# First layer of the 128-row expert tiles in wide products, with the sum on VectorE, and a gate in five operations

**Profile.** One profiled execution on the slowest core, in us unless ns is written; L12 is line 12 of the kernel. 1 busy time (PEld: TensorE's weight loads), 2 busy tenths in 40 slices (PEclk: granted clock), 3 DMA queues, 4 the chain that ended last, 5 costly groups with the idle time before them and its releaser, 6 DMA issues.

```text
span 617.7 us, 15795 instructions
## 1 busy us (share of the span) xinstructions
PE 538.5 (87%) x4374; PEld 457.1 (74%) x4375; DVE 406.8 (66%) x1454; ACT 276.5 (45%) x628; POOL 245.7 (40%) x208
## 2 busy tenths in 40 slices
PE   5987787898844099999999999999999999999993
PEld 4764655676534078888888888888888888888782
DVE  2576989988998557386756667565656565655562
ACT  3548665765654144225343444443434352534342
POOL 2001378778788604333233333332333233333332
PEclk7679778768755579999999999999999999999998
DMA  9455436564542232633545444343333434333322
GB/s 256 136 177 171 137 129 207 187 206 137 179 138 85 88 104 75 75 44 53 95 66 92 83 60 60 43 58 44 53 51 45 58 43 60 44 43 35 54 28 27
DMA packets 78089, 57.50 MB, mean 93 GB/s; under 512 B 51346, under 2 KB 71699, under 8 KB 77907
## 3 DMA queue, kind: packets, MB, share of 16 engines
q1 hardware_dynamic: 63698, 38.37, 24.3%
q0 software_dynamic: 13296, 17.83, 17.4%
q10 hardware_dynamic: 1058, 0.85, 0.7%
HBM read 23.18 MB, written 24.55 MB: 77 GB/s over the span
## 4 chain that ended last, share of the span: by engine, by line
PE 57%; DVE 12%; POOL 11%; issue 7%; DMA 7%; ACT 3%; SPq 1%; DVEq 0%; ACTq 0%; POOLq 0%
PE banks L795 26%; PE banks L811 24%; POOL queues L560 5%; DMA out<-xT,token 5%; DVE stats L1104 3%; POOL rs L551 2%; POOL rsT L568 2%; DVE w_low L1194 2%; PE banks L634 2%; PE banks L706 1%; DMA uw<-up_b 1%; PE banks L694 1%; PE banks L714 1%; PE banks L674 1%; POOL rs L549 1%
## 5 line engine op out<-in xcount | busy, mean ns | idle before, releaser
L591 POOL DMA_INDIRECT out<-xT,token x71 | 116.5, 1641 | 246.7 <-DMA out<-xT,token 143.8
L795 PE MATMUL banks<-nb,w_high 128*128 128x256 f16 (+1 forms) x1248 | 197.9, 266 | 17.6 <-DMA nb<-queues 17.2
L811 PE MATMUL banks<-w_high,stage 128*128 x1136 | 188.3, 273 | 1.5 <-DVE stage L1411 0.7
L795 PE MATMUL banks<-nb,w_low 128*128 128x256 f16 (+1 forms) x624 | 163.7, 265 | 0.0
L811 PE MATMUL banks<-w_low,stage 128*128 x568 | 154.8, 273 | 0.0
L795 PEld LDWEIGHTS banks<-nb,w_high 128*128 x1248 | 115.2, 99 | 36.4 <-issue 18.5
L976 ACT ACTIVATE xb<-banks,feat 128x256 f32<-128x256 f32 (+1 forms) x312 | 117.9, 459 | 34.1 <-PE banks L795 25.2
L811 PEld LDWEIGHTS banks<-w_high,stage 128*128 128x128 f16 x1136 | 110.0, 98 | 16.4 <-issue 3.7
L992 ACT ACTIVATE xT<-act,gate 128x256 f32<-128x256 f32 x71 | 32.6, 501 | 194.9 <-DVE act L1442 187.5
L1411 DVE TENSOR_TENSOR stage<-xb,stage 128x512 f16<-128x512 f32 (+1 forms) x156 | 100.9, 647 | 5.4
L560 POOL DMA_INDIRECT queues<-h_rows,slot x64 | 72.5, 1133 | 42.0 <-DVE slot L1253 24.5
(11 more groups left out here) (183 smaller groups left out, 575.8 us busy)
## 6 DMA issues: line engine op xcount, KB each, us to landing
stage<-expert_w SPq DMA_DIRECT2D x32, 512.0 KB, 4.7
xb<-x SPq DMA_DIRECT2D x8, 512.0 KB, 7.4
out<-rb SPq DMA_DIRECT2D x8, 512.0 KB, 3.2
queues<-pad_row SPq DMA_DIRECT2D x9, 260.0 KB, 2.8
out<-xT,token POOLq DMA_INDIRECT x71, 3.9
queues<-h_rows,slot POOLq DMA_INDIRECT x64, 2.8
rb<-exp_b SPq DMA_DIRECT2D x1, 1024.0 KB, 6.2
nb<-queues SPq DMA_TRANSPOSE x39, 3.3
```

The lines of the kernel that those rows point to most:

```text
L591: nc.gpsimd.indirect_dma_start(out=out, out_offset=bass.IndirectOffsetOnAxis(ap=token[:, i.par, s:s + 1], axis=0), in_=yg[:, i.par, s, :], ...
L795: last = nc.tensor.matmul(ps_in(i, c), w[:, at], features(i)[:, v, k, :], start=(n == 0), stop=(n == 3 * DC - 1))
L811: last = nc.tensor.matmul(ps_out(i.par)[:, s, :], v[:, i.par, c, s * P:(s + 1) * P], w[:, at], start=(n == 0), stop=(n == 3 * FC - 1))
```

**Old kernel.**

- median of 3 runs: 620.65 us (619.59 to 621.27)
- profiled execution: time, span: 619.65 us, 617.7 us
- busy over the span: TensorE, VectorE, ScalarE, GpSimd: 87%, 66%, 45%, 40%
- 430 to 550 us (tiles of 256 rows): TensorE, VectorE busy: 120.00, 72.50 us of 120
- 550 to 580 us (128-row tiles begin): TensorE, VectorE busy: 29.63, 14.99 us of 30
- 580 to 617.7 us: TensorE, VectorE busy: 26.78, 19.61 us of 37.7
- granted TensorE clock, 430 to 580 us and 580 to 617.7 us: 1.00 and 0.93
- last three output transfers issued at: 600.63, 605.20, 609.62 us

**Computes.**

```python
probs = jax.nn.softmax(h_flat @ router_w, axis=-1)
gates, idx = jax.lax.top_k(probs, TOPK)
gates = gates / gates.sum(-1, keepdims=True)
combine = jnp.zeros((N, E), h_flat.dtype).at[jnp.arange(N)[:, None], idx].add(gates)
hid = jax.nn.relu(jnp.einsum('nd,edf->nef', h_flat, exp_w1) + exp_b1)
eout = jnp.einsum('nef,efd->ned', hid, exp_w2) + exp_b2
y = jnp.einsum('ned,ne->nd', eout, combine)
return x + y.reshape(x.shape)
```

**Modification.** In the tiles of 128 rows the first layer's high weights are multiplied with high and low rows together in one product of 256 columns, which lands in two halves of a place of 256 columns in PSUM ("main" and "rest"). The low weights meet the high rows in "main". ScalarE takes only "rest", scaled and with the bias, without Relu; VectorE adds scaled "main" to it, takes the maximum with zero into the high part, and the maximum less the high part into the low one. The first layer of such a tile waits for the splits of the tile before it. In all tiles the gate is computed as max(is_first, ratio) / (1 + ratio).

```diff
+                def half_layer_in(i, first=False):
+                    e = expert(i, load=True)
+                    pe.wait_ge(features_loaded[i.par], (i.half + 1) * 16)
+                    for c in range(FC):
+                        if c % 2 == 0:
+                            pe.wait_ge(hid_ready if first else split_low, (i.g - 1) * PAIRS + c // 2 + 1)
+                        at = [bass.ds(e * (DC * FF) + (k * FF + c * P), P) for k in range(DC)]
+                        both = [features(i)[:, :, k, :] for k in range(DC)]
+                        nc.tensor.matmul(ps_both(c), w_high[:, at[0]], both[0], start=True, stop=False)
+                        for k in range(DC):
+                            nc.tensor.matmul(ps_main(i, c), w_low[:, at[k]], both[k][:, 0], start=False, stop=False)
+                        last = nc.tensor.matmul(ps_both(c), w_high[:, at[1]], both[1], start=False, stop=True)
+                        if c % 2 == 1:
+                            last.then_inc(in_done, 1)
...
-                        last = nc.scalar.activation(hid[:, c, 0:i.rows], ps_in(i, c), ACT.Relu,
+                        whole = i.sub == SUB
+                        last = nc.scalar.activation(hid[:, c, 0:i.rows], ps_in(i, c) if whole else ps_rest(i, c),
+                                                    ACT.Relu if whole else ACT.Identity,
                                                     scale=1.0 / WSCALE, bias=feat[:, bass.ds(e * FC + (B1 + c), 1)])
...
+                def half_split(i, pair):
+                    n = i.g * PAIRS + pair + 1
+                    m = (i.g - WHOLE) * PAIRS + pair + 1
+                    dve.wait_ge(hid_ready, n)
+                    wait(dve, out_done, i.g - 1)
+                    s = slice(pair * 2, pair * 2 + 2)
+                    main = banks[:, pair, :].rearrange("p (c v s) -> p c v s", c=2, v=2)[:, :, 0]
+                    pre = hid[:, s, 0:P]
+                    V.scalar_tensor_tensor(pre, main, 1.0 / WSCALE, pre, ALU.mult, ALU.add).then_inc(joined, 1)
+                    dve.wait_ge(joined, m)
+                    V.tensor_scalar(hid_high[:, i.par, s, 0:P], pre, 0.0, None, ALU.max).then_inc(split_high, 1)
+                    dve.wait_ge(split_high, n)
+                    V.scalar_tensor_tensor(hid_low[:, i.par, s, 0:P], pre, 0.0, hid_high[:, i.par, s, 0:P], ALU.max,
+                                           ALU.subtract).then_inc(split_low, 1)
...
-                    V.tensor_scalar(is_first[:, n], field(i, ROW_FIRST, F32), tile_expert_f[:, bass.ds(i.g, 1)], None,
-                                    ALU.is_equal).then_inc(meta_taken, 1)
+                    V.scalar_tensor_tensor(share[:, n], field(i, ROW_FIRST, F32), tile_expert_f[:, bass.ds(i.g, 1)],
+                                           ratio[:, n], ALU.is_equal, ALU.max).then_inc(meta_taken, 1)
                     V.tensor_scalar(norm[:, n], ratio[:, n], 1.0, None, ALU.add).then_inc(gate_step, 1)
-                    dve.wait_ge(gate_step, i.g * 4 + 1)
+                    dve.wait_ge(gate_step, i.g * 2 + 1)
                     V.reciprocal(norm[:, n], norm[:, n]).then_inc(gate_step, 1)
-                    dve.wait_ge(gate_step, i.g * 4 + 2)
-                    V.tensor_tensor(second[:, n], norm[:, n], ratio[:, n], ALU.mult).then_inc(gate_step, 1)
-                    dve.wait_ge(gate_step, i.g * 4 + 3)
-                    V.tensor_tensor(norm[:, n], norm[:, n], second[:, n], ALU.subtract).then_inc(gate_step, 1)
-                    dve.wait_ge(gate_step, i.g * 4 + 4)
+                    dve.wait_ge(gate_step, i.g * 2 + 2)
                     dve.wait_ge(meta_taken, i.g + 1)
-                    V.tensor_tensor(norm[:, n], norm[:, n], is_first[:, n], ALU.mult).then_inc(norm_ready, 1)
-                    dve.wait_ge(norm_ready, i.g + 1)
-                    V.tensor_tensor(gate[:, i.par, n], norm[:, n], second[:, n], ALU.add).then_inc(gate_ready, 1)
+                    V.tensor_tensor(gate[:, i.par, n], norm[:, n], share[:, n], ALU.mult).then_inc(gate_ready, 1)
```

More of the change, by code:

```diff
@@ L222, in program @@
         norm = sb("norm", [P, SUB])
-        second = sb("second", [P, SUB])
-        is_first = sb("is_first", [P, SUB])
+        share = sb("share", [P, SUB])
         table = w_low[0:NONE_ROW + 1, 16 * CHUNK:24 * CHUNK].bitcast(F32)
@@ L375, in program @@
         fields_loaded = [sem("fields_loaded0"), sem("fields_loaded1")]
-        in_done, hid_ready, split_high, split_low, out_done, y_ready = (
-            sem(n) for n in ("in_done", "hid_ready", "split_high", "split_low",
+        in_done, hid_ready, joined, split_high, split_low, out_done, y_ready = (
+            sem(n) for n in ("in_done", "hid_ready", "joined", "split_high", "split_low",
                              "out_done", "y_ready"))
-        ratio_ready, meta_taken, gate_step, norm_ready, gate_ready, gated, added = (
-            sem(n) for n in ("ratio_ready", "meta_taken", "gate_step", "norm_ready", "gate_ready",
-                             "gated", "added"))
+        ratio_ready, meta_taken, gate_step, gate_ready, gated, added = (
+            sem(n) for n in ("ratio_ready", "meta_taken", "gate_step", "gate_ready", "gated", "added"))
         PAIRS = FC // 2
@@ L399, in ps_in, with ps_main, ps_rest, ps_both @@
             return banks[:, c // 2, (c % 2) * SLOTS:(c % 2) * SLOTS + i.rows]
+        def ps_main(i, c):
+            return banks[:, c // 2, (c % 2) * SLOTS:(c % 2) * SLOTS + P]
+        def ps_rest(i, c):
+            return banks[:, c // 2, (c % 2) * SLOTS + P:(c % 2 + 1) * SLOTS]
+        def ps_both(c):
+            return banks[:, c // 2, (c % 2) * SLOTS:(c % 2 + 1) * SLOTS].rearrange("p (v s) -> p v s", v=2)
         def features(i):
@@ L839, in _ @@
                         layer_out(Tile(h, c - 1))
-                layer_in(half_tile(WHOLE // 2, 0))
+                half_layer_in(half_tile(WHOLE // 2, 0), first=True)
                 layer_out(Tile(WHOLE // 2, -1))
-                layer_in(half_tile(WHOLE // 2, 1))
+                half_layer_in(half_tile(WHOLE // 2, 1))
                 layer_out(half_tile(WHOLE // 2, 0))
@@ L845, in _ @@
                     for c in (0, 1):
-                        layer_in(half_tile(h, c))
+                        half_layer_in(half_tile(h, c))
                         layer_out(half_tile(h, c - 1))
                 layer_out(half_tile(TILES // 2, -1))
-                layer_in(half_tile(TILES // 2, 0))
+                half_layer_in(half_tile(TILES // 2, 0))
                 layer_out(half_tile(TILES // 2, 0))
@@ L1447, in splits @@
                     for pair in range(PAIRS):
-                        split(i, pair)
+                        if i.sub == SUB:
+                            split(i, pair)
+                        else:
+                            half_split(i, pair)
                 for k in range(4):
```

**Predicted.** The seven 128-row tiles at the end decide, through VectorE's and ScalarE's loop growing from 5.7 to about 7.1 us. Four longer turns, less 0.4 us gate and 0.9 us slack, gave 620.65 + 4.5 = 625 us, range 621 to 628.5.

**Effect.** Slower: a run takes 0.82% more time than it did.

| | before | after |
|---|---|---|
| median of 10 runs each | 621.48 us (619.59 to 622.98) | 626.77 us (623.15 to 627.92) |
| profiled execution: time, span | 619.65, 617.7 us | 626.65, 624.8 us |
| 430 to 550 us: TensorE, VectorE busy of 120 us | 120.00, 72.50 us | 120.00, 66.30 us |
| first 128-row tile's first product to the issue of the last output transfer | 54.24 us | 61.02 us |

The ratio of after to before is 1.0082, 95% interval 1.0063 to 1.0101: slower by 3.9 to 6.3 us. The two profiled executions lie 7.1 us apart in span, more than the medians, because that of before is one of the fast ones of its kind. So the time difference is taken from the ratio, and the traces serve to see where it arises.

What follows compares the result with a forecast made beforehand.

Steps and rivals of the forecast that it cites:

- The main cause: In 128-row tiles an added VectorE operation on PSUM makes a pair 1.13 us, 1.8 us more a tile; loop 7.1 to 7.5.
- Nothing catches up: After the output-transfer wait at 576.96 us, the 5.7 us loop had caught up under TensorE's 7.1; the longer loop would not.
- 1.0 us less for TensorE in each 128-row tile: First layer of 128-row tiles: 16 wide and 16 narrow products make 3.3 us instead of 4.35; turn could be 6.1 us.
- The strongest way to the other side: Splits hide behind TensorE, a pair under 0.8 us, TensorE keeps 1.0 us on the last four tiles: 617 us; faster 0.11.
- the first layer's wait for the splits: In 128-row tiles the first layer now also waits for the previous tile's splits, not only ScalarE; no time given.
- A miscount: the gate: Gate loses two small operations in each of 39 tiles: nothing in the 256-row tiles, 0.4 us back at the end.
- four turns longer by 1.4 us each: From the transfer wait at 576.96 us, four turns run at about 7.1 instead of 5.7 us.
- slack before TensorE: In the last four turns, about 0.9 us of the added time was slack already, so the third-last scatter leaves 4.5 us later.

**Why the prediction was right, and where it was not.**

The kernel became slower, by 0.82% (0.63 to 1.01): 626.77 us against 621.48. Forecast were 625 us and a slower kernel, with a range from 621 to 628.5. The main cause was forecast as it came; two terms of the sum and one step on TensorE were not.

**The main cause: one more VectorE operation in each pair of a 128-row tile.** It was forecast that a pair would cost 1.13 us instead of 0.67, so that the loop of VectorE's splits, its output bias, ScalarE's gate multiply and the next activation would take 7.1 to 7.5 us instead of 5.7. That held: a pair took 1.12 us and the output biases came 7.3 to 7.5 us apart, where they had come 5.3 to 6.0 us apart. With that operation alone added to the kernel before, reading an idle bank, the kernel took 0.81 to 1.70% longer; with the operation alone taken out of the changed kernel, 0.28% (-0.04 to 0.61) of the 0.82% remained, and in the traces 1.9 of the 6.8 us by which the change lengthened the last stage, from the first 128-row tile's first product to the issue of the last output transfer. The loop matters although VectorE is busy for only 25.84 of the last 44.8 us: it does the splits of a tile before the output bias of the tile before, ScalarE can't multiply by the gate until the bias is there, and it does that before the next activation, which the next splits need. From the late gate to the third-last output transfer the chain of work that ended last in the changed kernel holds pieces of VectorE and ScalarE and none of TensorE.

**Nothing catches up.** It was forecast that the wait of a gate for an output transfer, at 576.96 us before, stays, and that the shorter loop had made up for it afterwards and the longer one would not. The wait was there at 577.48 us, and the third-last transfer, 23.67 us after that gate operation before, came 30.15 us after it in the changed kernel.

**The term that failed: 1.0 us less for TensorE in each 128-row tile, and a turn of 6.1 us.** It took 0.091 us for a product of 128 columns, which was 4.35 us divided by 48, and 0.116 us for one of 256 columns, from 2.79 us for 24 in the second layer. But the 0.091 us was no price of a product. At full pace a narrow product costs 57 ns and a wide one 110 ns, so the same columns cost the same, 0.34 and 0.33 us for a chunk. The rest of the 4.35 us comes with the weight addresses, which are worked out from the expert's number: with constant addresses the 48 narrow products took 2.7 us. The wide products, put in alone, left the time at 1.0009 of before (0.9978 to 1.0040), and TensorE's turn in the changed kernel was 7.25 us. This did not move the forecast much, since its loop of 7.1 to 7.5 us stood above either turn. It means that there was nothing to gain in exchange for the added operation. The strongest way to the other side, 617 us by TensorE's 1.0 us a tile, was therefore overrated: the gain did not exist, and when TensorE was given 1.2 to 1.8 us in each later tile by constant addresses the kernel stayed at 0.9986 (0.9961 to 1.0012), as the loop of 5.7 us and the output transfers were right behind it.

**A term named but not counted: the first layer's wait for the splits.** The forecast named it and gave it no time of its own. Alone on the kernel before it cost 0.16 to 0.66%, nearly all of it in one wait of 1.9 us behind the late gate. In the changed kernel that wait was 2.47 us, but VectorE's loop set the pace there, and the wait does not lie on the chain that ended last. By this trace, giving it nothing did the forecast no harm.

**A miscount: the gate.** The forecast said that the gate loses two operations; it goes from eight to five, and three of its six dependent steps go. In the late gate, 0.88 us passed from its first operation to the first split instead of 1.44. The forecast said 0.4 us would come back in the last stage and nothing in the 32 tiles of 256 rows. With the new gate alone the time was 0.9986 of before (0.9965 to 1.0007), which holds zero and the few tenths alike, and VectorE's 6 us less work between 430 and 550 us turned into idle time.

**The size.** Forecast was a third-last transfer 4.5 us later: four turns longer by 1.4 us each, less 0.4 us for the gate, less about 0.9 us that was slack before TensorE. These terms make 4.3. In the traces it was 7.0 us later, of which 0.5 us is that the late gate itself came later. From that gate to the first output bias it took 6.18 us instead of 4.81, 1.4 us more with the shorter gate in it, where 1.0 was forecast. The next three turns took 7.31, 7.53 and 7.31 us instead of 5.34, 5.95 and 5.74, which is 1.7 us more a turn and not 1.4. The slack was the other mis-sized term. It goes back to the last of these output biases before:

```profile
598.80 0.42 DVE L1442 SCALAR_TENSOR_TENSOR act<-banks,rb 128x256 f32<-128x256 f32 x1 [0.91 <-PE banks L811]
```

VectorE waited 0.91 us for TensorE there, but the bias before it had stood 0.51 us idle too, and this wait is already part of the 5.74 us. So nothing was left to take off.

By the ratio the kernel lost 3.9 to 6.3 us, less than the 6.8 us by which the last stage grew in the traces. What makes the difference, 1.7 us by the middle of the interval, is open. The forecast of 4.5 us lies in this interval although it counted too little for each turn and took off slack that was not there, so part of its closeness is luck.

The costs of the parts do not add up. In the traces the added operation alone lengthened the last stage by 8.1 us and the wait for the splits alone by 2.3 us, the whole change by 6.8. The traces also show how the two get in each other's way: the operation makes VectorE's loop the slower one, at 7.3 to 7.5 us a turn against TensorE's 7.25, and the wait delays TensorE, which is not on the chain then. With the operation taken out, TensorE sets the pace again, and the wait counts.

**What to carry to other kernels.**

Before one engine is relieved at another's cost, measure the loop of dependent work that passes through both: an engine that is busy 60% of a stage can still set its pace when its work stands in order ahead of what the others wait for. And divide a stretch by its number of products only where the products run back to back; compare the distance of starts in a stretch that is surely fed with that in the stretch in question, and when they differ, look for what else the engine's sequencer does there.

**What the runs showed of the hardware.**

TensorE's operations on addresses cost time in the stream of products. In loop tiles three products of 128 columns took 0.24 to 0.33 us with two address operations (46 and 32 ns) among them, and 0.17 us without, at a granted clock of 1.00. The profile calls TensorE busy all through. In the first two 128-row tiles, each behind a second layer of 5.25 us, most of this was hidden: a first layer took 3.06 to 3.08 us with the address operations and 2.68 us with constant addresses.

Such a stretch is also seen behind a wait. In the kernel after, TensorE waited 2.47 us for VectorE's splits and began a first layer of wide products at 579.92 us. From 580 to 583 us the granted clock was 0.50 (1.2 GHz), and a chunk of two wide and two narrow products took 0.64 us by the starts at 580.55 and 581.19 us. From 583.6 us on the clock was 1.00 (2.4 GHz), and the chunk from 583.60 to 583.93 us took 0.33 us. The next first layer, which began after an idle time of 0.25 us, took 4.38 us or 0.55 us a chunk, also at 1.00. The stretch at the lower clock is not on the chain that ended last. That the sequencer works out addresses ahead while TensorE is held up, by a long layer or a wait, is a reading that fits these stretches and was not tried.
